# Second attention layer by tiles of 128 queries, the mixture of experts by chunks of 2, 1 and 1 tiles, and a new order of all steps

### What does this kernel compute?

```python
def _L0_ffn_ref(x, ...):                      # x: layer norm of the first layer's output
    h = _rms(x, n1_w)
    q, k, v = _rms(heads(wq), qn_w), _rms(heads(wk), kn_w), heads(wv)
    scores = einsum('bhqd,bhkd->bhqk', q, k) * HD ** (-0.5)
    attn = softmax(where(causal, scores, -inf))
    ao = einsum('bhqk,bhkd->bhqd', attn, v) ... @ wo.T;  ao[:, :, :M] = 0
    x = x + ao
    xf = _rms(x, n2_w)
    probs = softmax(xf @ gate_w.T);  wts = top 2 of probs, normalised
    o0 = gelu(xf @ e0_up.T) @ e0_down.T
    o1 = silu(xf @ e1_w1.T) * (xf @ e1_w2.T) @ e1_down.T
    o2 = gelu(gelu(gelu(xf @ e2_l1.T) @ e2_l2.T) @ e2_l3.T) @ e2_l4.T
    o3 = gelu(gelu(xf @ e3_down.T) @ e3_up.T) @ e3_out.T
    return x + (wts * (o0, o1, o2, o3)).sum   # channels from M on
```

### What was edited?

MX, MT, SH, EX, PV, OT and N2 go by a tile t of 128 queries in place of a half; MT and SH take all 16 heads of a tile at once (4 DMAs for 8). EX and PV take keys in pairs of tiles, with one matmul of 128 columns for each key tile, where a half had one of up to 256 columns. From AO on, work goes by the chunks (tiles 0 and 1, tile 2, tile 3), each with hidden buffers of its own. The exponents of the gate are powers of e on GpSimd; ScalarE took them before. TABLE is new as a whole; WM falls from 162 matmuls to 111. The core of the diff:

```diff
+CHUNKS = ((0, 2), (2, 1), (3, 1))
...
-MX 1 0 3 1, XF 0, G 0, U0 0, MX 1 0 2 1, D3 0, U 0, L1 0, MT 1 0, H1 0, MX 1 1 3 0, L2 0, MX 1 1 2 1, WM 7
-SH 1 0, EX 1 0 0 1, GT 0, EX 1 0 3 1, MX 1 1 2 0, WM 2, EX 1 0 2 0, WM 6, GX 0, EX 1 0 3 0, EX 1 0 0 0, MX 1 1 3 1, U3 0, L3 0
-Z 1, RT 0, MT 1 1, EX 1 0 1 0, EX 1 0 2 1, EX 1 0 1 1, DA 0, DA 1, SH 1 1, EX 1 1 1 0, EX 1 1 2 0, EX 1 1 1 1, PV 1 0 0, EX 1 1 0 1
-EX 1 1 0 0, PV 1 0 1, PV 1 0 2, EX 1 1 2 1, EX 1 1 3 1, EX 1 1 3 0, PV 1 0 3, PV 1 1 0, PV 1 1 1, PV 1 1 2, OT 1 0, PV 1 1 3, OT 1 1, N2 1 0
-N2 1 1, DB 0, OUT 0, AO 1, WO2 1, Y 1, T2 1, WM 19, T3 1, XF 1, WM 1, L1 1, GT 1, D3 1
-GX 1, U0 1, RT 1, U 1, L2 1, G 1, U3 1, H1 1, L3 1, DA 2, DA 3, DB 1, OUT 1
...
+SH 1, EX 1 1 0 1, EX 1 0 0 0, MX 2 0 1, WM 6, EX 1 0 0 1, MX 2 0 0, PV 0 0 0, MK 1 0, EX 1 1 0 0, PV 0 1 0, MT 2, SH 2, MK 1 1
+MX 3 0 1, PV 1 0 0, OT 0, PV 1 1 0, OT 1, EX 2 1 1 1, EX 2 1 0 1, N2 0, N2 1, MX 3 1 0, EX 2 0 1 1, AO 0, WM 4, EX 2 0 0 1
+WO2 0, Y 0, T2 0, EX 2 0 0 0, EX 2 0 1 0, T3 0, MX 3 0 0, WM 4, EX 2 1 1 0, PV 2 0 0, XF 0, EX 2 1 0 0, MX 3 1 1, D3 0
+U0 0, G 0, GT 0, MT 3, L1 0, U3 0, GX 0, PV 2 0 1, RT 0, PV 2 1 0, Z 1, SH 3, EX 3 0 0 0, EX 3 0 0 1
+EX 3 0 1 0, PV 2 1 1, OT 2, U 0, N2 2, EX 3 0 1 1, PV 3 0 0, AO 1, H1 0, EX 3 1 0 0, EX 3 1 1 0, EX 3 1 0 1, PV 3 0 1, EX 3 1 1 1
+WO2 1, Y 1, T2 1, L2 0, T3 1, PV 3 1 0, PV 3 1 1, OT 3, DA 0, XF 1, N2 3, DA 1, U0 1, AO 2
+L1 1, GT 1, D3 1, WO2 2, GX 1, Y 2, T2 2, L3 0, T3 2, U 1, U3 1, G 1, L2 1, XF 2
+RT 1, DB 0, GT 2, OUT 0, L3 1, D3 2, G 2, H1 1, U 2, GX 2, U3 2, L1 2, H1 2, U0 2
+RT 2, DA 2, L2 2, DA 3, L3 2, DB 1, DB 2, OUT 1, OUT 2
 """
...
-            def scores(h, x, i, pair):
-
-                pe.wait_ge(shift_ready[h, x], 16 * PT)
-                k = key_tile(h, i)
-                q = queries(h, k)
-                n, js = q.stop - q.start, (2 * pair, 2 * pair + 1)
-                dst = fill(*(("EX", h, x, i, j) for j in js))
+            def maxima_transposed(t):
+                until("max_read", [NTH["MX", t, x, j, a] for x in range(X) for j in range(J) for a in range(2 if t >= PT else 1)])
+                dst, = fill(("MT", t))
+                P.transpose(dst[0:J * G, 0:128], mneg[:, t].rearrange("p j g -> p (j g)"), ident).then_inc(filled, 1)
+
+            def scores(t, x, kp, pair):
+
+                pe.wait_ge(shift_ready[t], 16)
+                ks, js = keys(t, kp), (2 * pair, 2 * pair + 1)
+                dst = fill(*(("EX", t, x, kp, j) for j in js))
                 for a in range(2):
-                    for b, j in enumerate(js):
-                        rows = slice(SW * j, SW * j + SW)
-                        last = P.matmul(dst[b][:, n * a:n * a + n], qks[1][rows, 2 * x + a, tile(k)], qks[0][rows, 2 * x + a, q],
-                                        start=True, stop=True, skip_group_check=True)
-                        if a:
-                            last.then_inc(filled, 1)
-
-            def weigh(h, x, i):
-
-                k = key_tile(h, i)
-
-                if k < PT * h:
-                    pe.wait_ge(S["exp_done"], max(NTH["EX", h, x, i, j] for j in range(J)))
+                    for i, k in enumerate(ks):
+                        at = 128 * (len(ks) * a + i)
+                        for b, j in enumerate(js):
+                            rows = slice(SW * j, SW * j + SW)
+                            last = P.matmul(dst[b][:, at:at + 128], qks[1][rows, 2 * x + a, tile(k)], qks[0][rows, 2 * x + a, tile(t)],
+                                            start=True, stop=True, skip_group_check=True)
+                            if a == 1 and k == ks[-1]:
+                                last.then_inc(filled, 1)
+
+            def weigh(t, x, kp):
...
-                q = queries(h, k)
-                at_q = slice(q.start - TH * h, TH)
+                    fill(("PO", t))
                 for a in range(2):
-                    for j in range(J):
-                        at = SW * (J * (2 * x + a) + j) + (2 * D, 0)[a]
-                        last = P.matmul(bank(("PO", h, x))[SW * j:SW * j + SW, at_q], v2x[:, k, at:at + SW], p2[h, x, k][:, j, a, :],
-                                        start=a == 0 and i == 0, stop=a == 1 and i == PT * (h + 1) - 1, skip_group_check=True)
+                    for i, k in enumerate(ks):
+                        for j in range(J):
+                            at = SW * (J * (2 * x + a) + j) + (2 * D, 0)[a]
+                            last = P.matmul(bank(("PO", t))[SW * j:SW * j + SW, 128 * x:128 * x + 128], v2x[:, k, at:at + SW],
+                                            p2[t, x, kp][:, j, a, i, :], start=a == 0 and k == 0 and x == 0, stop=a == 1 and k == t,
+                                            skip_group_check=True)
                 last.then_inc(S["weighed"], 1)
...
-            def gate_exponents(h):
-                act.wait_ge(S["logits_ready"], NTH["GT", h])
-                A_(gl[:, 3], gl[:, 2], ACT.Exp).then_inc(S["gexp_ready"], 1)
...
+            def gate_exponents(c):
+                n = len(chunk(c))
+
+                pool.wait_ge(S["logits_ready"], NTH["GT", c])
+                Q.tensor_tensor(gl[:, 3, 0:n], euler[:].unsqueeze(2).broadcast_to([128, n, E]), gl[:, 2, 0:n], ALU.pow).then_inc(S["gexp_ready"], 1)
```

More of the change, by code:

```diff
@@ L85, in units_of, with keys @@
+def keys(t, kp):
+    return [k for k in (2 * kp, 2 * kp + 1) if k <= t]
 def units_of(step):
@@ L91, in units_of @@
     if name == "MX":
-        h, x, k, p = n
-        return [("MX", h, x, k, 2 * p + j, a) for j in range(2) for a in range(2 if h else 1)]
+        t, x, p = n
+        return [("MX", t, x, 2 * p + j, a) for j in range(2) for a in range(2 if t >= PT else 1)]
     if name == "EX":
-        h, x, k, p = n
-        return [("EX", h, x, k, 2 * p + j) for j in range(2)]
+        t, x, kp, p = n
+        return [("EX", t, x, kp, 2 * p + j) for j in range(2)]
     return [step] if name in FILLS else []
@@ L140, in places @@
         name, *n = step
-        sums = [("PO", *n[:2])] if name == "PV" and n[2] == 0 else []
+        sums = [("PO", n[0])] if name == "PV" and n[1:] == [0, 0] else []
         for u in units_of(step) + sums + ["WM"] * (name == "WM"):
@@ L276, in build @@
         loaded = {name: sem(name + "_loaded") for name in LOADS}
-        shift_ready = {(h, x): sem(f"shift_ready{h}{x}") for h in range(HALVES) for x in range(X)}
+        shift_ready = [sem(f"shift_ready{t}") for t in range(NT)]
         out_stored = sem("out_stored")
@@ L306, in tiles, with chunk_of @@
             return range(PT * h, PT * (h + 1))
+        def chunk_of(t):
+            return [c for c in range(len(CHUNKS)) if t in chunk(c)][0]
         def tile(t):
@@ L352, in once, with until @@
                     pe.wait_ge(done, n)
+            def until(done, ns):
+                pe.wait_ge(S[done], max(ns))
             def until_read(units):
@@ L414, in retained_scores @@
             def retained_scores(t, pair):
-                pe.wait_ge(S["copied1"], max(NTH["S1", s, t // PT, x] for s in range(2) for x in range(X)))
+                until("copied1", [NTH["S1", s, t // PT, x] for s in range(2) for x in range(X)])
                 dst = fill(*(("SC", t, 2 * pair + j) for j in range(2)))
@@ L464, in q2, with maxima @@
                 product(("Q2", t), [cT[:, tile(t)]], w["qkv2"], 3 * C)
-            def maxima(h, x, k, pair):
-                pe.wait_ge(S["copied2"], max([NTH["S2", 1, hh, x] for hh in range(h + 1)] + [NTH["S2", 0, h, x]]))
+            def maxima(t, x, pair):
+                h = t // PT
+                until("copied2", [NTH["S2", 1, hh, x] for hh in range(h + 1)] + [NTH["S2", 0, h, x]])
                 once(consts_made, 1)
-                n, js = 128 * (k + 1), (2 * pair, 2 * pair + 1)
+                n, js = 128 * (t + 1), (2 * pair, 2 * pair + 1)
                 ja = [(j, a) for j in js for a in range(2) if h or a == 0]
-                dst = dict(zip(ja, fill(*(("MX", h, x, k, j, a) for j, a in ja))))
+                dst = dict(zip(ja, fill(*(("MX", t, x, j, a) for j, a in ja))))
                 for a in range(2):
@@ L476, in maxima @@
                         out = dst[j, a][:, 0:n] if h else dst[j, 0][:, n * a:n * a + n]
-                        P.matmul(out, qks[0][rows, 2 * x + a, tile(k)], qks[1][rows, 2 * x + a, 0:n],
+                        P.matmul(out, qks[0][rows, 2 * x + a, tile(t)], qks[1][rows, 2 * x + a, 0:n],
                                  start=h == 1 or a == 0, stop=False, skip_group_check=True)
@@ new lines, in weigh @@
+            def weigh(t, x, kp):
+                ks = keys(t, kp)
+                if t not in ks:
+                    until("exp_done", [NTH["EX", t, x, kp, j] for j in range(J)])
+                else:
+                    until("exp_masked", [NTH["DG", t, x, j] for j in range(0, J, 1 if t >= PT else 2)])
+                    if t < PT:
+                        pe.wait_ge(S["exp_bounded"], NTH["MK", t, x])
```

(120 more changed lines are left out.)

306 lines of the change are left out of this document (126 added, 180 removed).

### What does the profiler show before the change?

One profiled execution on the slowest core, in us unless ns is written; L12 is line 12 of the kernel. 1 busy time (PEld: TensorE's weight loads), 2 busy tenths in 40 slices (PEclk: granted clock), 3 DMA queues, 4 the chain that ended last, 5 costly groups with the idle time before them and its releaser, 6 DMA issues.

```text
span 124.3 us, 2783 instructions; the slowest of 8 cores (121.5 to 124.3 us)
## 1 busy us (share of the span) xinstructions
PE 110.9 (89%) x1054; PEld 82.3 (66%) x1054; DVE 79.4 (64%) x234; ACT 73.2 (59%) x159; POOL 31.9 (26%) x64
## 2 busy tenths in 40 slices
PE   6929999869999999996999899999999998599990
PEld 4615976648677776473856477767796657388890
DVE  0259679456966799949728989996981124325652
ACT  4011774677366730699924595389999932199500
POOL 7039106001640002143751300020927400300000
PEclk9999999999999999999589999999999999999999
DMA  1999910000000000000000000000000001000001
GB/s 14 271 253 292 338 63 0 0 3 5 0 3 5 0 0 1 7 3 0 0 8 0 0 0 0 5 5 0 0 3 5 0 5 42 0 0 0 0 0 42
DMA packets 2060, 4.27 MB, mean 34 GB/s; under 512 B 192, under 2 KB 1280, under 8 KB 1920
## 3 DMA queue, kind: packets, MB, share of 16 engines
q1 hardware_dynamic: 1904, 3.84, 11.0%
q10 hardware_dynamic: 144, 0.26, 0.5%
HBM read 3.81 MB, written 0.26 MB: 33 GB/s over the span
## 4 chain that ended last, share of the span: by engine, by line
PE 62%; DVE 17%; ACT 9%; DMA 4%; issue 3%; POOL 2%; POOLq 1%; DVEq 0%
PE bank L562 14%; PE bank L528 8%; PE bank L374 7%; PE bank L381 5%; PE bank L569 5%; PE bank L599 5%; PE bank L504 4%; DVE mneg L884 4%; PE bank L477 4%; DMA x_in<-x_dram 4%; PE bank L438 3%; PE bank L482 2%; PE bank L420 2%; DVE stats L765 2%; ACT k_s L647 1%
## 5 line engine op out<-in xcount | busy, mean ns | idle before, releaser
L884 DVE TENSOR_REDUCE mneg<-bank 128x1 f32<-128x384 f32 (+3 forms) x48 | 25.4, 594 | 1.9 <-PE bank L482 1.7
L599 PE MATMUL bank<-zeros 128*128 128x256 bf16 x162 | 23.0, 289 | 1.1 <-DVE zeros L1004 1.1
L692 ACT ACTIVATE p<-bank 128x512 f32<-128x512 f32 (+1 forms) x48 | 20.9, 551 | 0.5 <-PE bank L504 0.5
L599 PEld LDWEIGHTS bank<-zeros 128*128 128x128 bf16 x162 | 16.1, 104 | 4.9 <-DVE zeros L1004 1.1
L1036 POOL TENSOR_SCALAR_AFFINE_SELECT p<-p 128x256 f32<-128x256 f32 x24 | 9.8, 420 | 27.1 <-ACT p L692 26.3
L528 PE MATMUL bank<-p,v2x 128*32 128x256 f32 (+1 forms) x192 | 10.5, 367 | 1.1 <-DVE p L891 1.1
L720 ACT ACTIVATE p<-bank 128x512 f32<-128x512 f32 (+1 forms) x14 | 7.6, 565 | 4.9 <-PE bank L562 4.8
L562 PE MATMUL bank<-xfT,sb_experts 128*128 128x256 f32 x36 | 8.9, 389 | 1.0 <-ACT xfT L622 1.0
L477 PE MATMUL bank<-k_s,q_s 32*128 32x128 f32 (+3 forms) x64 | 9.2, 362 | 0.3
L562 PE MATMUL bank<-p,sb_experts 128*128 128x256 f32 x40 | 9.4, 382 | 0.0
L622 ACT ACTIVATE cT<-bank 128x256 f32<-128x256 f32 x4 | 1.5, 383 | 13.2 <-PE bank L374 13.2
(11 more groups left out here) (144 smaller groups left out, 193.2 us busy)
## 6 DMA issues: line engine op xcount, KB each, us to landing
sb_experts<-experts_dram SPq DMA_DIRECT2D x1, 1600.0 KB, 13.6
sb_rope<-rope_dram SPq DMA_DIRECT2D x2, 512.0 KB, 7.5
sb_third<-third_dram SPq DMA_DIRECT2D x1, 322.0 KB, 9.0
sb_second<-second_dram SPq DMA_DIRECT2D x1, 258.5 KB, 7.1
sb_first<-first_dram ACTq DMA_DIRECT2D x1, 256.0 KB, 4.5
x_in<-x_dram SPq DMA_DIRECT2D x2, 128.0 KB, 4.5
out_dram<-x_in SPq DMA_DIRECT2D x2, 128.0 KB, 1.9
q_s<-mT SPq DMA_DIRECT2D x8, 4.0 KB
```

The source lines that it names most:

```text
L599: P.matmul(banks[b][:, 0:TH], zeros[:, 0:128], zeros[:, 0:TH], start=True, stop=True, skip_group_check=True)
L692: A_(p2[h, x, k][:, j].rearrange("p a n -> p (a n)"), src[:, 0:2 * (q.stop - q.start)], ACT.Exp, scale=float(D) ** -0.5).then_inc(S["exp_d ...
L884: V.tensor_reduce(out, scores, AX.X, ALU.max, negate=True).then_inc(S["max_read"], 1)
```

### How fast was the old version?

| | before |
|---|---|
| time, median of 3 runs | 126.54 us (126.18 to 126.76) |
| the profiled execution's own time | 126.04 us |
| its span on the slowest core | 124.3 us |
| busy: PE, DVE, ACT, POOL | 110.9, 79.4, 73.2, 31.9 us |
| of PE: matmuls of zeros (L599), 162 | 23.0 us |
| chain that ended last: PE, DVE, ACT, DMA | 62%, 17%, 9%, 4% |

### Faster or slower?

Faster: a run takes 4.2% less time than it did.

Before and after ran beside each other: 126.36 us before (median of 4, 125.85 to 126.76), 120.87 us after (median of 4, 120.64 to 121.71). The ratio is 0.958, with a 95% interval of 0.9521 to 0.9639: 4.2% faster.

The account below looks back on a forecast made before the run. ScalarE and the list's order were taken to set the time. 126.5 - 3.8 (attention) + 0.3 (tail) = 123.0 us, up to 2 us less for earlier exponents: 122.0 us predicted, range 118.5 to 126.0.

Parts of the forecast that it names:

- The attention ends 3.8 us earlier: Up to the last value sums: 2.6 us from saved table loads plus 1.2 us from moved activations end the attention 3.8 us earlier.
- up to 2 us more with the early exponents: Second half on ScalarE: tile 2's exponents start while DVE still takes tile 3's maxima, up to 2 us less.
- two table loads less ahead of the last sums: ScalarE: seven table changes become three at 1.28 us; two of four saved lie ahead of the last value sums, 2.6 us.
- two activations moved: ScalarE: two hidden activations of the first chunk, estimated 0.6 us each, move behind the last value sums, 1.2 us.
- 64 more score matmuls cost 3.8 us: TensorE in the attention: 160 score matmuls for 96, estimated 3.8 us, covered by first-chunk work that leaves this stretch.
- The tail doesn't shrink: After the last value sums: 18.1 + 1.9 us of records plus 3.0 us to the end, 23.0 us against 22.7 before.
- The count of records: TensorE after the last value sums: 152 narrow records and 8 wide ones, taking 18.1 + 1.9 us.
- the waits of the last chunk's chain are filled by the chunk before it: Tail: the other chunk's experts fill the waits of the last chunk's chain; no separate size given.

### Why the prediction came out as it did

The forecast was 122.0 us, 118.5 to 126.0; 120.87 us was measured. The main cause of the gain is that the attention is complete 4.1 us earlier (its last value sums end at 97.54 instead of 101.65 us), because the new list brings the second half's row maxima forward and lets exponents run beside them. Beside that, the chunks of one tile let the tail take up 5.0 us more of the first chunk's matmuls and still end 1.3 us sooner (21.4 instead of 22.7 us). The total came out near the forecast in part by luck: the first saving was put down to another cause, and the second was not forecast.

**The attention ends 3.8 us earlier, up to 2 us more with the early exponents.** The size was right, 4.1 us, and not the reason given for most of it. It was put down to ScalarE: two table loads less ahead of the last sums and two activations moved. The old list has eight loads behind the start, not seven, five of them ahead of the last sums; the new one has three, two of them ahead, so three loads went there and not two. But with just these three loads the attention ended at 107.09 us when tile 2's exponents were put behind tile 3's maxima, and at 103.81 us when the first layer's steps went in the old order, both later than before. Fewer loads thus don't suffice. What is needed is that DVE gets the second half's maxima early (57.68 instead of 65.71 us) and that ScalarE makes the exponents of one tile while DVE takes the maxima of the next (from 70.07 instead of 81.68 us). The first of these, the early order of the first layer, the prediction didn't have at all. With it undone alone the kernel took 127.53 us; on a core whose clock stayed at 1.000 the sums then ended at 100.34 us, 4.3 us later than on such a core of the changed kernel and no earlier than before the change. The second it priced at up to 2 us; undone alone the kernel took 130.76 us, a fall of the clock included, and an estimated 2 us or more of that is the overlap itself.

**64 more score matmuls cost 3.8 us.** Mis-sized. Two groups by line and shape on TensorE after the change, scores and value sums (count, busy time, mean ns of one):

```profile
L529 PE MATMUL bank<-q_s,k_s 32*128 32x128 f32 x160 | 10.9, 283 | 0.1
L552 PE MATMUL bank<-p,v2x 128*32 128x128 f32 x320 | 10.6, 275 | 0.0
```

The 160 score matmuls are busy 10.9 us; the 96 of before took 6.2 + 3.4 = 9.6 us: 1.3 us more. The value sums went from 192 records in 8.5 + 3.0 = 11.5 us to 320 in 10.6 us. Together the finer tiles cost 0.4 us. The columns are as many as before in both groups (64 x 256 + 32 x 128 = 160 x 128 for the scores), and longer runs of small matmuls have a better pace: 4 score matmuls took 0.44 us, 24 took 1.11 us. The term was set off against the first chunk's work that leaves the stretch, so its size didn't reach the sum.

**The tail doesn't shrink, 23.0 us for 22.7.** This step failed: it is 21.4 us. The count of records was sound. The matmuls end at 116.55 us (115.23 + 1.32), 19.0 us behind the sums, where 20.0 us were forecast, and TensorE is busy 18.95 us of that; so the records were priced 1.0 us too high. From the last matmul to the end it takes 2.35 us instead of 3.0: DVE's last addition ends 0.43 us behind it where it was 0.74 us, and the store of 64 KB lands in 1.5 us where that of 128 KB took 1.9. That the waits of the last chunk's chain are filled by the chunk before it was right, and worth more than thought: with chunks of 2 and 2 the tail took 25.2 us, and the kernel 125.55 us, no better than before within the interval.

**Gate exponents on GpSimd.** They counted for two of the table loads and for nothing in the sum. Undone in the new kernel, the tail took 22.6 us, 1.2 us more, and from the first chunk's gate to the last sums it lost 1.3 us against a core of the changed kernel at the same clock: ScalarE comes to these exponents later than GpSimd, and DVE's copy of tile 2's sums stands behind them. Cores at full clock took 119.7 us in place of 117.1. So undoing this part alone costs about 2.5 us at full clock, and the prediction gave it nothing. Done alone in the old kernel, it took 126.27 us, no change. That the old tail, with its wide matmuls, hides what the new one's small steps do not is an explanation and was not tested.

The gain can't be divided among the parts: with chunks of 2 and 2, the early order undone and the overlap undone, each alone, the kernel took 4.7, 6.7 and 9.9 us more, together far more than the 5.5 us there were to lose. In the last two TensorE's clock fell as well. At a clock of 1.000 the first two cost 3.7 and 4.8 us and the gate's exponents back on ScalarE 2.6 us, of a gain of 5.0 us (122.1 to 117.1 us), still more than the whole: each part needs the others. With the overlap undone no core kept its clock. How much it would be worth with the zeros placed anew wasn't tried.

### What carries over to other kernels?

Divide the span at the points where one stage hands over to the next, and read every variant by these points: here the two times, end of the attention and tail, told each part's effect, where total times told little. Where the clock fell in a variant, look for a core on which it didn't: that core gives the price of the wait alone. Work that leaves a stage isn't gone; it pays only if the next stage has a wait that it fills, so splitting the last stage (chunks of one tile) and moving work into it belong together. A list made as a whole should be undone in parts with care: each part shifts the waits, and with them the clock.

### What did the runs show of the hardware?

TensorE's granted clock fell after stretches in which it waited: it was 0.67 over 5 us of which TensorE was busy 2.57, then 0.50 for 10 us, and it was back at 0.96 behind 5 us with 4.93 us busy; that was the kernel with tile 2's exponents behind tile 3's maxima. A run of 32 records of value sums, 1.08 us in the changed kernel, took 1.94 us at 0.50. Not every core loses its clock over the same list: with the early steps in the old order, one core was busy 7.62 of 10 us from 50 to 60 us and then had 0.63 over 10 us, and another, busy 7.01 of 10 us, kept 1.00. The Trainium skill, TensorE: Matmul & The Clock Gate, "What's actually happening", gives two levels, 1.2 and 2.4 GHz; the traces agree, as 0.50 of full is the lower one and 32 records took 1.8 times as long at it.

A table load on ScalarE takes 1.28 us in every kernel. In the changed one the exponents end at 80.17 us (79.09 + 1.08), the load begins at 80.19, and the next activation starts at 81.48, 0.01 us behind its end. The Trainium skill, ScalarE: Activation LUTs, "What ACT_TABLE_LOAD costs", gives about 1283 ns for the load and about 1380 ns of drain on top of it; the trace agrees on the load and has no room for the drain, and the measurement decides.

GpSimd's power of e took 1.63 us on 128x8 values, where ScalarE's exponent takes 0.21 us. In the new kernel it pays all the same: for the later chunks ScalarE's comes with two loads of 1.28 us each, and for the first chunk ScalarE, busy with other steps, was done 1.2 us later (84.63 instead of 83.44 us, on a core that had been 0.28 us ahead).
